# The last routing work of a decoder layer placed inside the first expert tiles, the whole shared part behind the experts, an fp32 router, and late weight parts made on GpSimd

## The chip, the cores and the metric

One Trainium2 chip, one of its cores. The metric is the device time of one execution in microseconds (us), lower is better: 985.77 us before the change, the median of 3 runs (985.54 to 986.13).

## The reference

A decoder layer on 64 sequences of 64 tokens with 128 features (4096 tokens, which are 32 tiles of 128). Three residual blocks, each followed by a layer norm without gain:

```python
x = _layernorm(x + _L0_attn_ref(x, ...))              # gated selective scan, 256 inner channels
x = _layernorm(x + _L0_xattn_ref(ctx_1024, x, ...))   # 16 heads of 64; 64 queries on 128 keys per sequence
x = _layernorm(x + _L0_ffn_ref(x, ...))               # 32 experts, the best 4 per token, and a shared part

# inside _L0_ffn_ref
logits = flat.astype(jnp.float32) @ router_w.T + router_bias
topk_scores, topk_idx = jax.lax.top_k(softmax(logits), 4)      # then divided by their sum
h = silu(flat @ gate_w[e].T) * (flat @ up_w[e].T)              # for each chosen expert e, 128 hidden
out = sum over the 4 of score * (h @ down_w[e].T)
out = out + silu(flat @ sgate_w.T) * (flat @ sup_w.T) @ sdown_w.T   # shared part, 512 hidden
```

All inputs and outputs are float32.

## The kernel before

The kernel is one program with its order written out by hand: each engine has its own list of instructions, and semaphores are all that ties the lists together. An engine (and the queue of DMA issues on SyncE) works strictly in its own order, so a wait holds up everything that stands behind it on that engine. Within a stage all engines run loops of the same steps.

**Mixer** (`mixer_phase`): eight steps of 512 tokens. Matrices for fp32-exact products are split into a high part in the type float32r (a copy on ScalarE, `split_high`, L161) and the rest (a subtraction on VectorE, `split_low`, L164). The splits of the shared gate and up matrices and of the router matrix stand at the end of step k = 1 (L493, L612).

**Attention** (`step` in each engine's function of `back_phase`): 16 steps of four sequences (two token tiles), each of eight units s = 0 to 7. The layer norm of step k's two tiles comes at the end of its projection, one step later, and their routing one step after that, inside other steps: `route_x` (L1018, transpose on TensorE), `route_h` (L1271) and `route_lo` (L1511) split the turned tile into two parts, `route_l` (L1027) makes the logits with two products a tile, `route_add` (L1515) adds bias and the second product, `route_top` and `route_hot` find the best four and write them as ones and zeros. AS is 16, so the last four token tiles are routed as `route_...(AS)` and `route_...(AS + 1)` behind the loop.

**Ranking**. Tokens are handled in two groups of 16 tiles. For a group `rank_all`, `rank_low` (TensorE), `count`, `prefix`, `starts`, `places`, `meet`, `pick` and `slots` (VectorE) turn the ones into a row number for each token and choice, and `experts_of` into the expert of each tile of rows. GpSimd then sends every token tile four times to its rows in memory with an indirect DMA: 64 scatters a group (`scatter`, L622). Group 0 is ranked during attention steps 9 to 11 and its scatters are issued from step 11 on, some per unit (`some`, L1438 and L1458).

**Experts** (`expert_steps`, L842): each group has 96 tiles of rows, worked on in 24 quads of four tiles. A quad takes a load of rows (`take_rows`, L993), four transposes (`turn_rows`, L1177), a copy of the four experts' weights to a fixed place (`staged`, L1769; VectorE reads the experts' numbers from `eid`), gate and up products (`gate_up`, L1186), a silu on ScalarE, a product on VectorE (L1805), the down product (`down_rows`, L1198) and a store. The weights of 16 experts lie where attention had its buffers, so they are loaded after the last attention product (L969). Group 1's quads wait for all 64 scatters of group 1 (L981).

**Shared part** (`turn`, `hidden`, `down`, `shared`): eight groups of four token tiles, q = 0 to 7: four transposes, 24 products of 512 columns, 32 TensorE instructions for the down product. Before the change q = 0 stands between attention and the experts (L1227 to L1239), mixed with the routing of the last two token tiles; q = 1 to 7 (SH0 = 1) stand behind the experts.

**Sum and norm**: after its scatters GpSimd gathers the rows back, 64 gathers a group (`gather`, L628), VectorE adds them with their weights (`weigh`, L1756), then come layer norm and output.

So GpSimd's list from the end of attention on is: layer-norm scales of the last tiles (`spread`), what is left of group 0's scatters, 64 scatters of group 1, 64 gathers of group 0, 64 gathers of group 1 (L1487 to L1502).

## Time and profile before

| What | Value |
| --- | --- |
| median of 3 runs | 985.77 us |
| the profiled execution's own time | 984.86 us |
| its span | 983.0 us |
| TensorE busy | 891.4 us, 91% |
| VectorE busy | 723.5 us, 74% |
| ScalarE busy | 629.8 us, 64% |
| GpSimd busy | 456.1 us, 46% |

The rows come from one execution; the span is what the trace covers, and about 2 us lie around it. Times in the rows are counted from the start of the span. A busy share is an average over stages: the mixer ends near 182 us, attention near 700 us, the experts run from about 719 to 882 us, and the rest is shared part, sum and norm. "PE" is TensorE's products, "PEld" its weight loads, "DVE" VectorE, "ACT" ScalarE, "POOL" GpSimd, "SPq" the queue of SyncE's DMA issues. In brackets stands how long the engine was idle before an instruction and what ended that.

### The profile page before, as it was taken

The page shows a single profiled execution, that of the slowest core. Times are in us where ns is not written, and L with a number is a line of the kernel's source. Part 1 is how long each engine was busy: PE and PEld are TensorE (multiplying, and loading weights), DVE is VectorE, ACT ScalarE, POOL GpSimd, SP SyncE. Part 2 cuts the span into 40 slices and gives each one's busy share as a digit, 9 for nine tenths or more (in the row PEclk, how much of TensorE's full clock was granted, in tenths as well). Part 3 has the DMA queues.
Part 4 walks back from the last instruction along what each step waited for, and adds up shares of the span by engine and source line. Part 5 has one row for each costly group of instructions (what it writes and reads, how often), then busy time and mean ns, then how long its engine had stood idle before and what let it go on. Part 6 is the DMA issues. An engine that isn't in the chain of part 4 may idle for free.

```text
span 983.0 us, 19703 instructions
## 1 busy us (share of the span) xinstructions
PE 891.4 (91%) x5992; PEld 752.1 (77%) x5992; DVE 723.5 (74%) x1762; ACT 629.8 (64%) x1826; POOL 456.1 (46%) x535
## 2 busy tenths in 40 slices
PE   6898998999999999999989999999789979999980
PEld 4565665788888887888877877888679979987870
DVE  3877998766677767777788888889876636785665
ACT  6877887687767776767766766666435535543225
POOL 1001003453444434343435665445267757777774
PEclk9999999999999999999999999999989989999996
DMA  9732300000000000000000050010547757872223
GB/s 284 268 141 96 118 1 12 12 12 3 10 12 12 11 0 11 11 11 2 11 13 12 30 165 28 17 34 33 151 126 222 222 167 200 219 193 52 54 53 113
DMA packets 86919, 77.08 MB, mean 78 GB/s; under 512 B 8768, under 2 KB 76736, under 8 KB 85952
## 3 DMA queue, kind: packets, MB, share of 16 engines
q1 hardware_dynamic: 78656, 59.43, 19.9%
q0 software_dynamic: 8192, 16.79, 6.0%
q8 instruction: 34, 0.56, 0.2%
q14 instruction: 37, 0.30, 0.1%
HBM read 38.44 MB, written 35.65 MB: 75 GB/s over the span
## 4 chain that ended last, share of the span: by engine, by line
PE 47%; issue 17%; DVE 14%; POOL 11%; ACT 9%; DMA 1%; DVEq 0%; ACTq 0%; POOLq 0%
PE PZ L1089 8%; PE PB L935 7%; PE PA L1081 7%; POOL xs_rows L625 6%; PE PU L1053 6%; PE PB L1115 4%; PE PA L1194 2%; ACT probs L1293 2%; PE PZ L1194 2%; PE PU L1204 2%; DVE nmx L1673 2%; POOL got L631 2%; PE PZ L1166 2%; PE PB L1174 2%; PE PA L370 1%
## 5 line engine op out<-in xcount | busy, mean ns | idle before, releaser
L1293 ACT ACTIVATE probs<-PA,nmx 128x128 f32<-128x128 f32 x512 | 181.1, 367 | 145.7 <-DVE nmx L1673 145.5
L1455 POOL TENSOR_TENSOR pnorm<-probs,rec 128x512 f32<-128x512 f32 x90 | 94.5, 1050 | 195.1 <-DVE rec L1716 195.0
L631 POOL DMA_INDIRECT got<-y_rows,rows x128 | 126.7, 990 | 45.6 <-issue 37.2
L1089 PE MATMUL PZ<-pT,kvtok 128*128 128x512 f32 x256 | 133.0, 601 | 15.7 <-DVE pT L1701 15.5
L625 POOL DMA_INDIRECT xs_rows<-xall,rows x128 | 126.0, 985 | 45.6 <-issue 37.1
L935 PE MATMUL PB<-lat_hi,m_parts 128*128 128x256 f32 x492 | 139.5, 346 | 3.7 <-DVE lat_lo L1661 3.3
L1081 PE MATMUL PA<-kvT,qT 128*128 128x128 f32 x1024 | 135.0, 275 | 0.0
L1701 DVE COPY pT<-PB 128x512 f32<-128x512 f32 x128 | 88.1, 689 | 52.3 <-PE PB L1115 51.3
L1081 PEld LDWEIGHTS PA<-kvT,qT 128*128 128x128 f32 x1024 | 125.3, 191 | 0.6 <-issue 0.5
L1053 PE MATMUL PU<-oT_hi,n_parts 128*128 128x256 f32 x512 | 122.4, 302 | 0.4 <-DVE oT_lo L1679 0.2
L1673 DVE TENSOR_REDUCE nmx<-PA 128x4 f32<-128x512 f32 x128 | 87.4, 683 | 30.9 <-PE PA L1081 30.0
L935 PEld LDWEIGHTS PB<-lat_hi,m_parts 128*128 128x128 f32 x492 | 84.2, 188 | 30.9 <-issue 19.5
L1293 ACT ACTIVATION_READ_ACCUMULATOR probs<-PA,nmx 128x1 f32 x512 | 104.7, 205 | 0.0
L1053 PEld LDWEIGHTS PU<-oT_hi,n_parts 128*128 128x128 f32 x512 | 87.6, 189 | 1.4 <-DVE oT_lo L1679 0.7
L1679 DVE TENSOR_TENSOR oT_lo<-PZ,oT_hi 128x512 fp32r<-128x512 f32 x127 | 86.3, 680 | 0.5 <-ACT oT_hi L1307 0.2
L1307 ACT ACTIVATE oT_hi<-PZ 128x512 fp32r<-128x512 f32 x128 | 79.1, 618 | 4.5 <-PE PZ L1089 4.5
L1115 PE MATMUL PB<-ident,pnorm 128*128 128x128 f32 x512 | 77.2, 273 | 2.6 <-POOL pnorm L1455 2.1
L1194 PE MATMUL PA<-x,w_now 128*128 128x128 f32 x384 | 76.9, 283 | 0.9 <-DVE w_now L1784 0.9
L1194 PE MATMUL PZ<-x,w_now 128*128 128x128 f32 x384 | 76.2, 281 | 0.0
L939 ACT ACTIVATE qT<-PB 128x512 f32<-128x512 f32 x123 | 75.0, 610 | 0.0
L1053 PE MATMUL PU<-oT_lo,n_parts 128*128 128x256 f32 x256 | 71.9, 281 | 0.0
L1805 DVE TENSOR_TENSOR hidT<-silu,PZ 128x512 f32<-128x512 f32 x48 | 33.0, 687 | 51.4 <-ACT silu L1357 50.9
(256 smaller groups left out, 2055.1 us busy)
## 6 DMA issues: line engine op xcount, KB each, us to landing
xs_rows<-zero_rows SPq DMA_DIRECT2D x24, 512.0 KB, 5.3
xj<-xs_rows SPq DMA_DIRECT2D x48, 256.0 KB
y_rows<-yj SPq DMA_DIRECT2D x48, 256.0 KB, 2.7
xin<-in_x_dram SPq DMA_DIRECT2D x8, 256.0 KB, 3.1
raw<-in_ctx_dram SPq DMA_DIRECT2D x32, 64.0 KB, 2.3
raw<-xall SPq DMA_DIRECT2D x32, 64.0 KB, 2.1
xs_rows<-xall,rows POOLq DMA_INDIRECT x128
w<-in_L_ffn_gate_w_dram SPq DMA_DIRECT2D x2, 1024.0 KB, 6.4
```

Source lines behind the costliest of these rows:

```text
L625: pl.indirect_dma_start(xs_rows[g][:, :], bass.IndirectOffsetOnAxis(ap=rows[:, k, i:i + 1], axis=0), xall[:, i, :], None).then_inc(s_sc[g] ...
L631: pl.indirect_dma_start(got[:, i % GT * TOPK + k, :], None, y_rows[:, :], bass.IndirectOffsetOnAxis(ap=rows[:, k, i:i + 1], axis=0)).then_ ...
L935: last = pe.matmul(dst[:, j * AT:j * AT + AT], l, r, start=(m == 0), stop=(m == 2))
L1053: last = pe.matmul(psN[:, 0:AT], l, r, start=(hd + j == 0 and m == 0), stop=(hd + j == HEADS - 1 and m == 2))
L1081: last = pe.matmul(psS[u % 2][:, c * P:c * P + P], qT[g][:, b, 2 * c:2 * c + 2, :].rearrange("p h q -> p (h q)"), kvT[p2][:, b * P:b * P + ...
L1089: pe.matmul(psO[u % 2][:, :], kvtok[p2][:, u % AB, :], pt[u % 2][:, :], start=True, stop=True).then_inc(s_O, 1)
L1115: last = pe.transpose(psT[:, c * P:c * P + P], pn[u % 2][:, c, :], t["ident"][:, :])
L1194: last = pe.matmul(dst[j % 2][:, i * P:i * P + P], ws[j * G4 + i][:, lo:lo + P], x4[j % 2][:, i * P:i * P + P], start=True, stop=True)
L1293: act.activation(pr[u % 2][:, c, :], psS[u % 2][:, c * P:c * P + P], ACT.Exp, bias=nmx[u % 2][:, c:c + 1], accum_out=sm[u % 2][:, c:c + 1] ...
L1455: pl.tensor_tensor(pn[u % 2][:, :, :], pr[u % 2][:, :, :], rec[u % 2][:, :].rearrange("p (c o) -> p c o", o=1).broadcast_to([P, 4, P]), AL ...
L1673: dve.tensor_reduce(nmx[u % 2][:, :], psS[u % 2][:, :].rearrange("p (c m) -> p c m", m=P), AX.X, ALU.max, negate=True).then_inc(s_mx, 1)
L1701: dve.tensor_copy(pt[u % 2][:, :], psT[:, :]).then_inc(s_ptc, 1)
```

## The change

1. **First expert quads while the last two token tiles are routed.** Between attention and the experts nothing of the shared part is left. `expert_steps` begins at once, and `route_x`, `route_h`, `route_l`, `route_add`, `route_top`, `route_hot` of AS + 1 and the ranking of group 1 now stand inside its step k = -1 and k = 0, behind `turn_rows`, `staged` and `gate_up` of the first quads on each engine. The expert numbers of group 0 are made during attention (k = 12), those of group 1 at (0, 1).
2. **Row numbers in two pieces.** The first choice's row numbers of group 1 are made for four tiles (`FEW`) at (-1, 3) and for the other twelve at (0, 1), and GpSimd's scatters wait for each piece.
3. **All of the shared part at the end.** SH0 = 0: eight groups q behind the experts; `soften(1)` moves there too.
4. **fp32 router.** One float32 product a tile in place of two float32r products; `route_lo` and one addition go.
5. **Late weight parts on GpSimd.** The splits of the shared gate and up matrices become four operations on GpSimd ahead of its other work; the router matrix needs none.
6. **Smaller ones:** one more scatter of group 0 in each attention step from 11 on; the last three tiles' sums are made in two parts.

```diff
-    rou = temp.sb("router_raw", [P, E])
...
-              ([d[:, :] for d in t["sgT"]], sg), ([d[:, :] for d in t["suT"]], su), ([t["rT"][:, i, 0:E] for i in range(2)], rou)]
-    PREPARED = 14
+              ([d[:, :] for d in t["sgT"]], sg), ([d[:, :] for d in t["suT"]], su)]
+    PREPARED = 11
+    SPLIT = 8
...
-            if early and k == 1:
-                act.wait_ge(s_rest, 16 * len(rest_loads))
-                for i in range(3, 6):
-                    split_high(act, i)
         steady(act, step)
+
+    def parts(pl):
+        pl.wait_ge(s_rest, 16 * len(rest_loads))
+        pl.wait_ge(s_split, 4)
+        late = splits[3:]
+        for (high, low), raw in late:
+            pl.tensor_tensor(high, raw[:, :], t["one"][:, 0:1].broadcast_to(list(high.shape)), ALU.mult).then_inc(s_split, 1)
+        pl.wait_ge(s_split, 4 + len(late))
+        for (high, low), raw in late:
+            pl.tensor_tensor(low, raw[:, :], high.bitcast(F32), ALU.subtract).then_inc(s_split, 1)
...
+            if isinstance(k, int) and k == 1:
+                parts(pl)
...
-SETS = [(4 * g, 4) for g in range(GT // 4)] + [(GT + 2 * p, 2) for p in range(6)] + [(28, 3), (31, 1)]
+SETS = [(4 * g, 4) for g in range(GT // 4)] + [(GT + 2 * p, 2) for p in range(6)] + [(28, 1), (29, 2), (31, 1)]
...
-    SH0 = 1
+    SH0 = 0
...
+    FEW = 4
...
+    def weights_at(n, j, i):
+
+        return (ws3[i] if isinstance(n, int) and n == NB - 1 else ws[j * G4 + i])[:, :]
+
+    def rows_bank(n, j):
+
+        return psQ if isinstance(n, int) and n < NB else eX[j % 2]
+
+    def down_bank(n, j):
+
+        return psN if isinstance(n, int) and n < NB - 1 else eY[j % 2]
...
-        sp.wait_ge(s_Np, LAST)
...
-            pe.wait_ge(s_rl, k - 1)
+            pe.wait_ge(s_rh, k - 1)
             for i in range(2):
-                dst = psX[:, 256 + i * 2 * E:256 + (i + 1) * 2 * E]
-                xh, xl = (x[:, i * P:i * P + P] for x in (x2h, x2l))
-                pe.matmul(dst, xh, t["rT"][:, :, 0:E], start=True, stop=False, skip_group_check=True)
-                last = pe.matmul(dst[:, 0:E], xl, t["rT"][:, 0, 0:E], start=False, stop=True, skip_group_check=True)
+                last = pe.matmul(psX[:, 256 + i * E:256 + (i + 1) * E], x2T[:, i * P:i * P + P], t["rT"][:, :], start=True, stop=True)
...
+                if isinstance(k, int) and (k, s) == (12, 6):
+                    pe.wait_ge(s_h, k)
+                    pe.wait_ge(s_ei, 3)
+                    pe.matmul(psX[0:1, 0:P], eidq[:, 0:1], t["ident"][:, :], start=True, stop=True).then_inc(s_ep, 1)
...
+                if isinstance(k, int) and (k, u) == (-1, 2):
+                    route_x(AS + 1, None)
+                if isinstance(k, int) and (k, u) == (-1, 3):
+                    route_l(AS + 1)
                 gate_up(k, products[0])
                 if len(turns) < 2:
                     down_rows(k, downs[0])
+                if isinstance(k, int) and (k, u) == (-1, 3):
+                    rank_all(1, psT)
+                    rank_low(1)
+                if isinstance(k, int) and (k, u) == (0, 1):
+                    pe.wait_ge(s_ei, 6)
+                    pe.wait_ge(s_incl, 2)
+                    pe.matmul(psT[0:1, P:2 * P], eidq[:, 1:2], t["ident"][:, :], start=True, stop=True).then_inc(s_ep, 1)
 
         steady(pe, step)
         route_x(AS, False)
@@ -1224,30 +1263,9 @@
         route_l(AS)
         project(12)
         project(14)
-        turn(0)
         pe.wait_ge(s_res, AS)
         pe.wait_ge(s_ptc, LAST)
         finish(psT)
-        hidden(0, 0)
-        hidden(0, 1)
-        route_x(AS + 1, None)
-        hidden(0, 2)
-        route_l(AS + 1)
-        hidden(0, 3)
-        rank_all(1, psN)
-        rank_low(1)
-        down(0)
-        pe.wait_ge(s_ei, 6)
-        pe.wait_ge(s_cnt, 2)
-        for g in range(2):
-            last = pe.matmul(psN[0:1, g * P:g * P + P], eidq[:, g:g + 1], t["ident"][:, :], start=True, stop=True)
-        last.then_inc(s_ep, 1)
-
-        pe.wait_ge(s_ee, 2)
-        pe.wait_ge(s_pl, 4)
-        pe.wait_ge(s_sg, 4 * SH0)
-        pe.wait_ge(s_hs, 4 * SH0)
-        pe.wait_ge(s_sh, SH0)
...
+                if isinstance(k, int) and (k, u) == (-1, 2):
+                    route_h(AS + 1)
+                    copy_x2(AS + 1)
                 gate(k, products[0])
                 if len(turns) < 2:
                     copy_down(k, downs[0])
@@ -1379,16 +1396,9 @@
         route_h(AS)
         act.wait_ge(s_Np, LAST)
         act.activation(res[:, :], psN[:, 0:AT], ACT.Copy).then_inc(s_res, 1)
-        turn(0)
-        hidden(0, 0)
-        hidden(0, 1)
-        route_h(AS + 1)
-        copy_x2(AS + 1)
-        hidden(0, 2)
-        hidden(0, 3)
-        soften(1)
...
         turn(SH0)
+        soften(1)
...
-                    some((2, 2, 2, 1, 2, 2, 1, 0)[s])
+                    some((2, 2, 2, 2, 2, 2, 1, 0)[s])
...
-            if j % GT == 0:
-                pl.wait_ge(s_slot, TOPK + j // GT + 1)
+            if j in (0, FEW):
+                pl.wait_ge(s_slot, TOPK + 1 + j // FEW)
+            elif j % GT == 0:
+                pl.wait_ge(s_slot, TOPK + j // GT + 2)
...
-        def route_lo(k):
-            dve.wait_ge(s_rh, k - 1)
-            dve.tensor_tensor(x2l[:, :], psX[:, 0:2 * P], x2h[:, :].bitcast(F32), ALU.subtract).then_inc(s_rl, 1)
...
+        def places_some(lower, n, lo, hi):
+            dve.wait_ge(s_tiles, 10)
+            dve.scalar_tensor_tensor(out=incl[:, :, lo:hi], in0=bt(base[:, :].rearrange("p (e o) -> p e o", o=1), [P, E, hi - lo]),
+                                     scalar=float(P), in1=incl[:, :, lo:hi], op0=ALU.mult, op1=ALU.add).then_inc(s_pl, 1)
+            dve.wait_ge(s_pl, 2 * n + 3)
+            dve.tensor_tensor(place[:, lo:hi, :], lower[:, lo:hi, :], incl[:, :, lo:hi].rearrange("p e t -> p t e"), ALU.add).then_inc(s_pl, 1)
+
+        def slots_some(n, lo, hi):
+            dve.wait_ge(s_pl, 2 * n + 4)
+            dve.tensor_tensor(hit[0][:, lo:hi, :], hot[:, GT + lo:GT + hi, 0:E], place[:, lo:hi, :], ALU.mult).then_inc(s_hit, 1)
+            dve.wait_ge(s_hit, TOPK + n + 1)
+            dve.tensor_reduce(slotf[:, 0, GT + lo:GT + hi], hit[0][:, lo:hi, :], AX.X, ALU.add).then_inc(s_sl, 1)
+            dve.wait_ge(s_sl, TOPK + n + 1)
+            dve.tensor_copy(rows[:, 0, GT + lo:GT + hi], slotf[:, 0, GT + lo:GT + hi]).then_inc(s_slot, 1)
...
+                if isinstance(k, int) and (k, u) == (-1, 2):
+                    route_add(AS + 1)
+                    dve.wait_ge(s_L, AS)
+                    route_top(AS + 1)
+                    route_hot(AS + 1)
+                if isinstance(k, int) and (k, u) == (-1, 3):
+                    count(1, psT)
+                    prefix(1)
+                    starts(1)
+                    dve.wait_ge(s_rk, 4)
+                    places_some(lower, 0, 0, FEW)
+                    slots_some(0, 0, FEW)
+                    experts_of(1)
                 if g is not None:
                     for i in range(G4):
                         weigh(4 * g + i, u)
-                if isinstance(k, int) and k == 0 and u:
-                    meet(u)
-                    pick_b(u)
-                    slots_b(u)
+                if isinstance(k, int) and (k, u) == (0, 1):
+                    expert_numbers(1, psT)
+                    places_some(lower, 1, FEW, GT)
+                    slots_some(1, FEW, GT)
+                if isinstance(k, int) and k == 0 and u > 1:
+                    meet(u - 1)
+                    pick_b(u - 1)
+                    slots_b(u - 1)
+                if isinstance(k, int) and (k, u) == (0, 3):
+                    meet(3)
+                    pick_b(3)
+                    slots_b(3)
...
-        turn(0)
         added(AS, psT)
         stats_f(AS)
         dve.wait_ge(s_fst, 2 * AS)
         aggregate_f()
-        hidden(0, 0)
         normed(AS)
-        hidden(0, 1)
-        route_lo(AS + 1)
-        hidden(0, 2)
-        route_add(AS + 1)
-        dve.wait_ge(s_L, 2 * AS)
-        route_top(AS + 1)
-        route_hot(AS + 1)
-        hidden(0, 3)
-        count(1, psN)
-        prefix(1)
-        starts(1)
-        dve.wait_ge(s_rk, 4)
-        places(1, psX[:, :].rearrange("p (t e) -> p t e", e=E))
-        meet(0)
-        pick(1, 0)
-        slots(1, 0)
-        experts_of(1)
-        shared(0)
-        dve.wait_ge(s_ep, 1)
-        for g in range(2):
-            dve.tensor_copy(eid[:, g * XTG[0]:g * XTG[0] + XTG[g]], psN[0:1, g * P:g * P + XTG[g]]).then_inc(s_ee, 1)
+        lower = psX[:, :].rearrange("p (t e) -> p t e", e=E)
...
-        sums(*ENDS[2])
+        sums(ENDS[2][0], 1)
         scales(1, *ENDS[1])
+        sums(ENDS[2][0] + 1, ENDS[2][1] - 1)
```

The waits `pe.wait_ge(s_wt, 96)` ahead of `expert_steps` on TensorE and `dve.wait_ge(s_wt, 96)` in `staged` (all expert weights there) are in both kernels.

## Rows read from the trace of the kernel before

**Rows 1.** The page, busy time: us, share, instructions.

```profile
PE 891.4 (91%) x5992; PEld 752.1 (77%) x5992; DVE 723.5 (74%) x1762; ACT 629.8 (64%) x1826; POOL 456.1 (46%) x535
```

**Rows 2.** Timeline of POOL: start us, us, engine, line, operation, count, idle before.

```profile
708.25 0.96 POOL L625 DMA_INDIRECT xs_rows<-xall,rows  x1 [0.30 <-issue]
717.68 0.95 POOL L625 DMA_INDIRECT xs_rows<-xall,rows  x1 [8.47 <-DVE rows L1606]
...
798.46 0.96 POOL L625 DMA_INDIRECT xs_rows<-xall,rows  x1 [0.30 <-issue]
806.28 0.99 POOL L631 DMA_INDIRECT got<-y_rows,rows  x1 [6.86 <-DMA y_rows<-yj]
...
970.71 0.99 POOL L631 DMA_INDIRECT got<-y_rows,rows  x1 [0.30 <-issue]
```

**Rows 3.** Timeline of SyncE's DMA issues, 690 to 730 us.

```profile
698.34 3.35 SPq L961 DMA_DIRECT2D w<-in_L_ffn_down_w_dram  x1
```

**Rows 4.** DMA issues from 640 us on: count, KB, us from issue to landing.

```profile
w<-in_L_ffn_down_w_dram SPq DMA_DIRECT2D x1, 1024.0 KB, 10.6
```

**Rows 5.** Timeline of PE, 690 to 800 us.

```profile
719.12 1.18 PE L1183 MATMUL PB<-ident,xj 128*128 128x128 f32 x8 [0.50 <-DVE eid L1843]
...
727.95 1.06 PE L1204 MATMUL PU<-w_now,hidT 128*128 128x128 f32 x8
...
797.87 1.16 PE L1204 MATMUL PU<-w_now,hidT 128*128 128x128 f32 x8 [0.52 <-DVE hidT L1805]
```

**Rows 6.** One stretch: us, busy us of five engines (count), PEclk, DMA share.

```profile
720.00:722.00 2.00, 1.14 (x6) 0.88 (x5) 2.00 (x8) 1.98 (x3) 1.48 (x2) 0.50 0.49 146
```

**Rows 7.** Timeline of DVE, 704 to 720 us.

```profile
704.46 0.60 DVE L1653 TENSOR_SCALAR x2s<-a_h,f_mv,f_rstd 128x128 f32<-128x128 f32 x2
...
707.66 0.22 DVE L1520 TENSOR_TENSOR logits<-PU,rbias 128x64 f32<-128x64 f32 x1
...
710.18 0.68 DVE L1747 TENSOR_TENSOR hsT<-sgs,PZ 128x512 f32<-128x512 f32 x1
...
714.75 1.00 DVE L1591 TENSOR_TENSOR place<-PU,incl 128x512 f32<-128x512 f32 x1
715.79 0.69 DVE L1596 TENSOR_TENSOR hit<-hot,place 128x512 f32<-128x512 bf16 x1
...
717.23 0.17 DVE L1606 CAST rows<-slotf 128x16 uint32<-128x16 f32 x1
...
719.85 2.43 DVE L1784 COPY w_now<-w 128x384 f32 x8 [0.79 <-DVE eid L1843]
```

**Rows 8.** Timeline of PE in the shared part.

```profile
913.44 0.48 PE L1166 MATMUL PA<-sx_hi,sgT_hi 128*128 128x512 f32 x1
...
923.05 0.48 PE L1166 MATMUL PA<-sx_hi,sgT_hi 128*128 128x512 f32 x1
```

**Rows 9.** Timeline of DVE, end of the kernel.

```profile
961.11 0.68 DVE L1754 TENSOR_TENSOR sh<-PB,xall 128x512 f32<-128x512 f32 x1
...
969.21 3.24 DVE L1760 SCALAR_TENSOR_TENSOR sh<-got,wts,sh 128x128 f32<-128x128 f32 x12 [4.15 <-DMA got<-y_rows,rows]
...
973.87 1.51 DVE L1760 SCALAR_TENSOR_TENSOR sh<-got,wts,sh 128x128 f32<-128x128 f32 x4
```

**Rows 10.** Timeline of ACT, end of the kernel.

```profile
972.83 4.72 ACT L1407 ACTIVATE ob<-sh,c_nb,c_rs 128x128 f32<-128x128 f32 x12 [5.15 <-DVE c_nb L1900]
...
980.05 0.49 ACT L1407 ACTIVATE ob<-sh,c_nb,c_rs 128x128 f32<-128x128 f32 x1 [0.43 <-DVE c_nb L1900]
```

**Rows 11.** Timeline of DVE in the mixer.

```profile
23.07 1.29 DVE L533 SCALAR_TENSOR_TENSOR delta<-PA,logd 128x512 f32<-128x512 f32 x2 [2.63 <-ACT logd L489]
...
69.18 0.68 DVE L166 TENSOR_TENSOR sgT_lo<-sgate_raw,sgT_hi 128x512 fp32r<-128x512 f32 x1
```

**Rows 12.** Groups of instructions: count, busy us, mean ns, idle before.

```profile
L1455 POOL TENSOR_TENSOR pnorm<-probs,rec 128x512 f32<-128x512 f32 x90 | 94.5, 1050 | 195.1 <-DVE rec L1716 195.0
```

**Rows 13.** Timeline of DVE in attention step k = 12.

```profile
560.12 0.69 DVE L1701 COPY pT<-PB 128x512 f32<-128x512 f32 x1 [0.68 <-PE PB L1115]
```

88 lines of the change are left out of this document (44 added, 44 removed).

## The prediction

> **What bounds the kernel now.** The busy shares come first [rows 1]: TensorE 91%, GpSimd 46%. By them one would guard TensorE. The chain of waits, read next, says otherwise for the last third, and the timeline of GpSimd shows why [rows 2]: from 717.68 us, where the first row numbers of group 1 release it after 8.47 us of idleness, it issues 64 scatters without a pause to 798.46 (80.78 / 63 = 1.28 us each), waits 6.86 us for the last store of group 0, then gathers 128 times in a row from 806.28 to 970.71. The kernel ends some 12 us after that. So from the moment when the first row numbers of group 1 exist, time passes at GpSimd's pace: **a scatter that starts 1 us later ends the kernel about 1 us later**. TensorE is the second line and runs beside it: group 0's experts are through at 797.87 + 1.16 = 799.03 [rows 5], about when the scatters are. Then the timeline of VectorE at the end [rows 9]: the shared part's last addition is at 961.11, and with the statistics behind it VectorE is free at 965.06, where it waits 4.15 us for gathered rows. That 4.15 us is all the room that TensorE's line has in the tail.
>
> The sum has four terms; times are those of the old trace, as if nothing ahead had moved.
>
> **Mixer: -1.0 us.** VectorE loses three splits that begin at 69.18 [rows 11]; they overlap, so a large one counts 0.6 and the small one 0.1, 1.3 us in all. They stand ahead of the statistics that the row scales of the next step need, on a busy VectorE. GpSimd gets four operations of about 1.05 us each (its row for this size [rows 12]) when the loads are there, near 20 us, where it has nothing else to do, and VectorE there idles 2.63 us waiting for ScalarE [rows 11]. Bounds: -1.3 (all of it counts), and +2.9, if each of the four stops VectorE for its full length (4.2 - 1.3). I take -1.0, by the idle row. The Trainium skill (GPSIMD Engine Reference, Key points) says that GpSimd shares its SBUF interfaces with VectorE and collides with VectorE instructions that have two SBUF inputs, which speaks against this edit: the sum by it would be the +2.9 end. The idleness of 2.63 us is the number that I set against it; no run here shows the collision itself at that place.
>
> **Attention: +0.3 us.** Per step VectorE loses one subtraction of 256 columns (at most the 0.68 of a 512-column one) and one addition of 0.22 us [rows 7]. If VectorE's time counted there, 14 steps would give up to -12.6 us. But in step 12 VectorE waits 0.68 us for TensorE's transposes, between the two places that get shorter [rows 13], so the gain becomes more waiting. TensorE's router products stay four short instructions a pair of tiles. Added: one tiny product for group 0's expert numbers, and one more scatter in each of five steps, on GpSimd, which has room (46%). I take +0.3, bounds -12.6 and +0.5, and count the low end as unlikely for the reason given.
>
> **Routing of the last two tiles: +8.4 us.** This is where the change is decided.
> (a) Its start. Now the last normed rows are ready at 704.46 + 0.60 = 705.06 and the logits' addition is at 707.66 [rows 7], since TensorE has only shared-part products around it. In the changed order TensorE waits first for all expert weights, then for the first load of rows, turns four tiles, and only then comes `route_x`; VectorE copies four weights before `route_add`, behind the same wait. The last weight load is issued at 698.34 and lands 10.6 us later [rows 3, 4], at **708.94**; in the old order that wait is over before anyone reaches it. The rows' load is issued right behind it; its 256 KB are a twelfth of the 3 MB ahead, 0.9 us of the 10.6. So: 709.8 rows there; four transposes 0.6 (eight took 1.18 [rows 5]) and two for the router 0.4: 710.8; ScalarE copies x, then the router's tile, 1.2: 712.0; the next four transposes lie beside that; the product and its handover 0.4 to 1: `route_add` at about 713.0. Bounds: 711.3 (rows land with the weights, the copies hidden) and 713.8 (TensorE at 1.2 GHz). It was 707.66: 5.3 us late. The Trainium skill (DMA: Bandwidth & Descriptors, Queues, rings and completion order) says that an SDMA engine consumes one ring's descriptors in order; by it the rows cannot be there before the weights, by sharing they could be, and the sum would be 0.9 us lower.
> (b) From the addition to the first row numbers. Now 707.66 to 717.23 + 0.17 = 717.40, 9.74 us. Off: the second addition (0.25 with its gap) and one shared-part product (0.68, of which 0.65 counts). On: four weight copies of the second quad, 2.43 / 8 = 0.30 each, 1.2 us [rows 7]. The four ranking operations on 16 tiles (0.69, 1.00, 0.69, 0.69) become four tiles': 3.07 us to about 1.1, since a small one never takes under 0.17. Sum 9.74 - 0.9 + 1.2 - 2.0 = 8.0: first numbers at 721.0, 3.6 us late.
> (c) From the first four tiles to the other twelve. Four scatters last 4 x 1.28 = 5.1 us. Between the pieces VectorE has `experts_of` (0.6), two products (0.69 each), eight weight copies (2.4): free at 725.4. But it first needs the expert numbers of group 1, whose product stands on TensorE behind down(0), turn(3), gate_up(2), down(1), and down(0) needs VectorE's first product at 722.3. A whole quad takes (797.87 - 727.95) / 23 = 3.04 us at full clock [rows 5], these four pieces about 4.0: 726.3; at half clock 730.3. TensorE stood idle before, and where it did so in the old trace the granted clock fell to 0.50 [rows 6], the 1.2 GHz level, so I take the middle, 728.3. Then 0.2 + 2.7 us for twelve tiles: 731.2. The fifth scatter used to start at 717.68 + 4 x 1.28 = 722.8. **GpSimd runs dry and its remaining 60 scatters are 8.4 us late.** Bounds: +4.7 (711.3, full clock, no wait) and +11.
>
> What hides it? Nothing: group 0's last scatters, which now trail to 708.25 [rows 2], go out earlier, but that only lengthens the wait of 8.47 us behind them. Group 0's experts no longer bound: they start earlier and end near 799 while the scatters end at 807.
>
> **Tail: +4.2 us.** The eighth shared group costs TensorE one period, 923.05 - 913.44 = 9.61 us [rows 8], behind the experts, on a line with 4.15 us of room [rows 9]. The last addition goes from 961.11 to 970.7, the next sums from 969.21 to 974.7, +5.5. Summing one tile first (four dependent instructions, 1.51 with one tile at 973.87) in place of three (3.24) gives 1.3 to 1.7 back ahead of ScalarE's 12 norms at 972.83 [rows 10]: +3.8, and what follows costs 0.4. Bounds: 0 (gathers still last, if TensorE finds a shorter period) and +9.6. The extra table load for `soften(1)` lies beside the first products.
>
> **Sum.** -1.0 + 0.3 + 8.4 + 4.2 = +11.9 us on the profiled execution's 984.86, which is 996.8; that execution lies 0.9 under the median of 985.77, so **997.7 us**. Its own range is 994 to 1001: the routing term alone spans -3.7 and +2.6 around its value.
>
> **The rivals.**
> 1. Light delay, 0.20, about 991: (a) to (c) at +4.7, or the tail's term near 0, which is -0.7 + 4.7 + 1 to 4. For it: each handover was taken at its slower middle. Against it: the granted clock of 0.50 after idleness.
> 2. Heavy delay, 0.15 in all, about 1004: TensorE at half clock through all of (c), routing +11, tail +7. For it: rows 6. Against it: most of (b) and (c) is VectorE's time, which does not follow that clock. Here too belongs, with 0.04 by itself, that GpSimd's four operations stop VectorE in the mixer: +2.9 in place of -1.0, 1001.6 us. The rule of the Trainium skill cited above stands for it.
> 3. The other side, faster, 0.13, about 982. Mechanism: the shared group's products leave the routing path, and the weights do not gate it. The point from which it decides is when weights and first rows are there: by 705.06, when the normed rows are ready, rather than 708.94. Then route_add keeps 707.66, the first numbers come 1.7 us early at 715.7 and the rest follow before GpSimd is dry; -1.7, -1.0, and no tail cost if gathers stay last, -2 to -5 in all with the 0.6 us that go ahead of the norm. Against it stands the landing row [rows 4].
> 4. No change, 0.06, 985.8: the tail's 4 us just cancels a gain of that kind.
> 5. The edit in two pieces does not do what it says: the four-tile piece starts GpSimd earlier but it idles before the fifth scatter. That is part of the forecast, no case by itself.
>
> The forecast itself has 0.46. A measurement of this kernel can tell about 0.2% (2 us) from no change. Faster: 0.13. Same: 0.06. Slower: 0.46 + 0.20 + 0.15 = 0.81. The range from 986 to 1004 leaves out the faster case and part of the heavy one.
>
> **What the changed profile would show.** Mixer: no `sgT_lo` on VectorE near 69, and the step after it about 1 us earlier. Routing: VectorE's logits addition of AS + 1 behind its first weight copies, later than 711 in old time; TensorE idle from about 701 to 709. GpSimd: four scatters, then an idleness of 3 to 6 us released by `rows`, the second piece. Then the distance from first scatter to the end: old 983.0 - 717.7 = 265.3 us; the forecast has it at about 274, of which the dry spell is half. Tail: VectorE's last shared addition after the last gather has landed, not before. Wrong, if the logits addition comes before the weight copies' wait ends, if no idleness parts the fourth and fifth scatter, or if VectorE still waits for gathered rows at the end.

## The result: 998.45 us, and the profile after

The changed kernel takes **998.45 us** (median of 4 runs, 994.57 to 999.88), the kernel before 985.65 us beside it; the ratio is 1.0126, 95% interval 1.0094 to 1.0158. Its profiled execution took 999.88 us with a span of 997.8 us, against 984.86 and 983.0. The forecast was 997.7 us, slower, by way of a late routing, a dry spell of GpSimd and a tail that TensorE ends.

The busy shares tell little: TensorE's falls by one point, from 91% [rows 1] to 90% (895.5 us). In the chain of waits that ended last, TensorE's share of the span grows from 47% to 53%, and that of "issue" (an engine waits for nothing that the profile shows) falls from 17% to 9%.

GpSimd's timeline of the kernel after is to be read against [rows 2] (start us, us, engine, line, operation, idle before it and its releaser):

```profile
719.96 1.03 POOL L632 DMA_INDIRECT xs_rows<-xall,rows  x1 [19.11 <-DVE rows L1616]
...
730.35 0.97 POOL L632 DMA_INDIRECT xs_rows<-xall,rows  x1 [5.43 <-DVE rows L1616]
...
813.73 0.99 POOL L638 DMA_INDIRECT got<-y_rows,rows  x1 [6.83 <-DMA y_rows<-yj]
...
976.97 0.95 POOL L638 DMA_INDIRECT got<-y_rows,rows  x1 [0.30 <-issue]
```

The first scatter is at 719.96 where it was at 717.68, then come four of them and the dry spell of 5.43 us. The last scatter and the first gather are 7.5 us late (805.94 for 798.46, 813.73 for 806.28). The last gather is only 6.26 us late (976.97 for 970.71), and the kernel ends 15.2 us later: so something other than the gathers now ends it.

TensorE and VectorE around the first expert quads, kernel after [rows 5, 7]:

```profile
707.50 1.09 PE L1207 MATMUL PB<-ident,xj 128*128 128x128 f32 x4 [8.96 <-DMA w<-in_L_ffn_down_w_dram]
...
711.95 0.63 PE L1218 MATMUL PA<-x,w_now 128*128 128x128 f32 x2
...
714.51 0.38 PE L1058 MATMUL PB<-mask,ones 128*128 128x512 bf16 x1
...
889.57 1.16 PE L1232 MATMUL PU<-w_now,hidT 128*128 128x128 f32 x8 [0.52 <-DVE hidT L1848]
```

```profile
711.18 0.22 DVE L1527 TENSOR_TENSOR logits<-PU,rbias 128x64 f32<-128x64 f32 x1 [2.64 <-PE PU L1049]
...
719.50 0.17 DVE L1616 CAST rows<-slotf 128x4 uint32<-128x4 f32 x1
...
727.13 0.24 DVE L1594 CAST eid<-PB 1x96 int32<-1x96 f32 x1 [3.32 <-PE PB L1256]
...
729.90 0.17 DVE L1616 CAST rows<-slotf 128x12 uint32<-128x12 f32 x1
...
980.99 0.68 DVE L1779 TENSOR_TENSOR sh<-PB,xall 128x512 f32<-128x512 f32 x1
```

TensorE stands still for 8.96 us. The profile names the last weights as what ended this wait, but they came first and the rows second. The weights' issue and its row among the DMA issues (count, KB, us from issue to landing):

```profile
695.58 3.38 SPq L981 DMA_DIRECT2D w<-in_L_ffn_down_w_dram  x1
```

```profile
w<-in_L_ffn_down_w_dram SPq DMA_DIRECT2D x1, 1024.0 KB, 10.9
```

The weights landed at 695.58 + 10.9 = 706.5 us. The semaphore of the first load of rows, for which TensorE also waits, is complete at 707.40 in the trace, 0.9 us later, and TensorE starts at 707.50. The 16 gate and up products of the first quad then run at 0.63 us a pair (a granted clock of 0.50 from 707.5 to 714 us, which is 1.2 GHz; pairs of the second quad take 0.39 at 2.4 GHz), and the counting product (`ones`, 714.51) stands behind them. Between the two pieces VectorE waits 3.32 us for the expert numbers.

The end of the kernel after, ScalarE [rows 10]:

```profile
981.11 6.26 ACT L1417 ACTIVATE ob<-sh,c_nb,c_rs 128x128 f32<-128x128 f32 x16 [7.55 <-DVE c_nb L1920]
988.06 4.72 ACT L1417 ACTIVATE ob<-sh,c_nb,c_rs 128x128 f32<-128x128 f32 x12 [0.50 <-DVE c_nb L1920]
...
995.29 0.49 ACT L1417 ACTIVATE ob<-sh,c_nb,c_rs 128x128 f32<-128x128 f32 x1 [0.43 <-DVE c_nb L1920]
```

The wait of 4.15 us for gathered rows [rows 9] is gone. The last shared addition ends the kernel, with ScalarE's norms behind it.

**A yardstick.** Runs of one kernel differ by up to 7 us (b_pieces2 below: 976.83 to 983.86), and part of it comes from TensorE's clock in the first 57 us. Two kernels whose instructions are the same up to 50 us show it. One stretch of the kernel before (us; busy us of TensorE, its weight loads, VectorE, ScalarE and GpSimd; granted clock; DMA):

```profile
20.00:57.00 37.00, 31.42 (x140) 22.23 (x138) 25.56 (x33) 29.61 (x36) 0.00 (x0) 0.95 0.68 240
```

The same stretch of experiment b_one below:

```profile
20.00:57.00 37.00, 33.35 (x147) 23.83 (x146) 26.50 (x34) 28.73 (x37) 0.00 (x0) 0.86 0.66 237
```

With a granted clock of 0.86 in place of 0.95 (and 0.91 in place of 1.00 in the 20 us ahead of it), VectorE's second scan of step 1 starts at 64.27 us in place of 61.88. The mean alone doesn't set that time: b_pieces below has 1.00 and 0.95 like the kernel before, and its scan starts at 59.97. Its clock is 1.00 from 48 to 52 us, where the kernel before has 0.63, and there lies TensorE's work for which VectorE waits next (3.40 us in b_pieces, 5.06 before). So traces are compared from that scan's start. "Gathers" and "end" below are the first gather's and the last norm's start behind it. One kernel profiled twice (b_pieces and b_pieces2) gave 739.9 and 739.0, 911.8 and 911.0, so differences under 1 us say nothing. Each ratio is to runs of the kernel before that were measured beside it.

| kernel | median us | ratio to before (95%) | scan at | gathers | end |
|---|---|---|---|---|---|
| before | 985.65 | | 61.88 | 744.4 | 918.2 |
| after | 998.45 | 1.0126 (1.0094 to 1.0158) | 62.49 | 751.2 | 932.8 |
| a_ahead | 986.55 | 1.0006 (0.9985 to 1.0027) | 61.60 | 740.4 | 921.9 |
| a_start | 995.83 | 1.0097 (1.0067 to 1.0127) | 62.58 | 750.8 | 930.4 |
| a_one | 996.67 | 1.0101 (1.0064 to 1.0138) | 64.40 | 749.6 | 930.7 |
| a_tail | 993.53 | 1.0090 (1.0063 to 1.0118) | 62.66 | 750.6 | 925.2 |
| b_pool | 980.63 | 0.9948 (0.9927 to 0.9969) | 64.13 | 741.7 | 916.2 |
| b_one | 981.14 | 0.9947 (0.9930 to 0.9964) | 64.27 | 741.7 | 915.8 |
| b_fp32 | 986.17 | 0.9998 (0.9984 to 1.0012) | 62.77 | 745.0 | 918.6 |
| b_both | 982.74 | 0.9964 (0.9949 to 0.9980) | 63.24 | 742.0 | 915.9 |
| b_pieces | 979.38 | 0.9941 (0.9926 to 0.9955) | 59.97 | 739.9 | 911.8 |
| b_pieces2 | 980.17 | 0.9937 (0.9914 to 0.9959) | 62.88 | 739.0 | 911.0 |
| c_best | 983.79 | 0.9983 (0.9969 to 0.9996) | 60.13 | 741.8 | 914.2 |
| d_swap | 981.38 | 0.9954 (0.9938 to 0.9970) | 59.92 | 739.9 | 913.1 |

By it the change costs 932.8 - 918.2 = 14.6 us. That divides into -2.3 us for the mixer and the fp32 router (b_both's end), +9.2 us up to the first gather (751.2 - 742.0, the routing), and +7.7 us behind it (181.6 us from the first gather to the end, 173.9 in b_both). Of the 7.7 us, 1.6 are not the change's work: in the profiled execution TensorE's granted clock falls once more near 960 us, as a_start below shows by contrast. The medians, 12.8 us apart, are nearer to the rest.

### The profile page after: what moved, and what is told of

It reads as the page before. It is cut to its first block, busy times and chain, and to the rows that moved or that the text cites. A ratio compares the mean times of both kernels' runs of the same rounds, so it can differ in the third digit from the quotient of the medians.

```text
span 997.8 us, 19668 instructions
## 1 busy us (share of the span) xinstructions
PE 895.5 (90%) x5992; PEld 755.4 (76%) x5992; DVE 715.0 (72%) x1732; ACT 629.9 (63%) x1823; POOL 459.3 (46%) x539
## 4 chain that ended last, share of the span: by engine, by line
PE 53%; DVE 14%; ACT 12%; issue 9%; POOL 8%; DMA 2%; SPq 1%; DVEq 0%; ACTq 0%; POOLq 0%
PE PZ L1105 8%; PE PB L955 7%; PE PA L1097 7%; POOL xs_rows L632 6%; PE PU L1069 5%; PE PB L1131 4%; PE PB L1194 3%; PE PA L1218 2%; PE PZ L1218 2%; PE PU L1232 2%; ACT probs L1311 2%; PE PZ L1186 2%; PE PA L372 2%; DVE nmx L1700 2%; PE PA L1186 2%
```

## The experiments

**a_ahead: the whole routing of the last two tiles ahead of the weights' wait.** From the kernel after:

```diff
         finish(psT)
+        route_x(AS + 1, None); route_l(AS + 1); rank_all(1, psT); rank_low(1)
         pe.wait_ge(s_wt, 96)
         expert_steps(pe, expert_step)      # these calls go from steps (-1, 2), (-1, 3)
 # VectorE, ahead of its expert steps:
+        route_add(AS + 1) ... count(1, psT); prefix(1); starts(1); places(1, lower)
+        meet(0); pick(1, 0); slots(1, 0); experts_of(1)       # 16 tiles in one piece
```

> The changed kernel, with the whole routing of the last two token tiles (transposes, fp32 router product, addition, choice, ranking, places, first row numbers of all 16 tiles in one piece) ahead of the wait for the expert weights on TensorE, ScalarE and VectorE; the expert quads behind it. Theory 1 (the routing waits behind the weights, and GpSimd paces all that follows): logits addition near 703.4 us in place of 711.18, row numbers near 712.2, 64 scatters without a gap, the last issued near 793 in place of 805.9; the last experts and the end come 10 to 13 us earlier, 986 to 989 us. Theory 2 (TensorE is the bound and the late routing is only beside it): the first quad's products start 2 to 3 us later than in the changed kernel, and the time stays within 2 us of its 998.5.

Measured: 986.55 us, 12 us less than the kernel after. VectorE's and GpSimd's timelines of a_ahead:

```profile
702.65 0.22 DVE L1522 TENSOR_TENSOR logits<-PU,rbias 128x64 f32<-128x64 f32 x1 [2.32 <-PE PU L1049]
712.18 0.17 DVE L1626 CAST rows<-slotf 128x16 uint32<-128x16 f32 x1
```

```profile
713.17 1.03 POOL L632 DMA_INDIRECT xs_rows<-xall,rows  x1 [13.47 <-DVE rows L1626]
801.97 0.99 POOL L638 DMA_INDIRECT got<-y_rows,rows  x1 [6.84 <-DMA y_rows<-yj]
```

Theory 1 holds (712.2 expected, 712.18 measured; 10 to 13 us expected, 11.9 by the medians and 10.9 by the yardstick). The edit changes two things at once, the place and the pieces; a_one below has the second alone, at 1 to 1.6 us. Yet the kernel is not faster than before: its end is 181.6 us behind the first gather, as in the kernel after. The tail's price stands apart from the routing's.

**a_start: only the start of the routing ahead of the wait.** The same diff with `route_x`, `route_l`, `route_add`, `route_top` and `route_hot` alone.

> The changed kernel, with only the start of that routing (transposes, router product, addition, choice of experts) ahead of the wait for the weights; ranking and row numbers stay behind the first quad's products on TensorE. Theory 1 says what gates the row numbers is everything that stands ahead of them behind the weights' wait, so the start alone brings little: TensorE's counting product moves from 714.51 to about 713 us, the first row numbers from 719.5 to about 718, the time by -1 to -2 us, 996.5 to 997.5. The working of my prediction, which charged 5.3 us to the start by itself, says -5 us, near 993.5.

Measured: 995.83 us, and by the yardstick the first gather 0.4 us earlier. VectorE's timeline of a_start:

```profile
703.81 0.23 DVE L1524 TENSOR_TENSOR logits<-PU,rbias 128x64 f32<-128x64 f32 x1 [2.31 <-PE PU L1049]
...
714.61 0.69 DVE L1563 COPY cnt<-PB 128x512 f32<-128x512 f32 x1 [4.72 <-remote]
719.17 0.17 DVE L1613 CAST rows<-slotf 128x4 uint32<-128x4 f32 x1
```

The addition came 7.4 us earlier (703.81 for 711.18), the row numbers 0.33 us (719.17 for 719.50), and even that is not more than chance: a_tail below, where nothing was edited up to here, has its row numbers 656.3 us behind the scan, a_start 656.6, the kernel after 657.0. VectorE waits 4.72 us with the ones ready, for the counting product, which stands on TensorE behind the first quad's half-rate products. Neither number was right: less than the -1 to -2 of theory 1, far from the -5 that a start counted by itself would give. A term of a chain is worth what the next one leaves: here a second gate lay right behind the first.

The medians still differ by 2.6 us, and the ends by 2.4 by the yardstick. Most of it, 1.6 us, lies in the tail, where nothing was edited: from the experts' last product to the last shared addition are 91.42 us in the kernel after and 978.68 - 888.81 = 89.87 in a_start. The granted clock shows why. A stretch of the kernel after, and the same of a_start:

```profile
960.00:964.00 4.00, 4.00 (x18) 3.56 (x17) 2.58 (x9) 0.60 (x1) 3.09 (x4) 0.57 0.19 49
```

```profile
960.00:964.00 4.00, 4.00 (x36) 3.91 (x35) 2.79 (x9) 0.46 (x1) 3.09 (x4) 1.00 0.19 49
```

With 0.57 in place of 1.00 TensorE does half the instructions in these 4 us. a_ahead has the same fall at that place of its tail, a_one a similar one, a_tail none. What sets it off stays open: TensorE had been idle for 1.75 us at 957 us, just ahead of it, and a_start has the same 1.75 us without a fall.

**a_one: the first row numbers in one piece, at the same place.**

```diff
-                    places_some(lower, 0, 0, FEW)
-                    slots_some(0, 0, FEW)
+                    places(1, lower); meet(0); pick(1, 0); slots(1, 0)
```

> The changed kernel, with the first row numbers of group 1 made for all 16 tiles in one piece, at the place of the first piece; nothing else moves. Theory 1 (GpSimd's dry spell of 5.43 us ahead of the fifth scatter counts): the first scatter 2 us later (near 722), no gap, the fifth near 727 in place of 730.35, the end 3 to 3.5 us earlier, about 995. Rival (the earlier first scatters are worth as much as the gap costs, or TensorE's first down product, held back 2 us more, decides): within 1 us of 998.5, or up to 2 us later.

Measured: 996.67 us. GpSimd's timeline of a_one (its scan stands at 64.40, so 1.9 us go off for comparison):

```profile
724.93 1.03 POOL L632 DMA_INDIRECT xs_rows<-xall,rows  x1 [21.55 <-DVE rows L1630]
814.03 0.99 POOL L638 DMA_INDIRECT got<-y_rows,rows  x1 [6.87 <-DMA y_rows<-yj]
```

The gap is gone and the first gather is 1.6 us earlier by the yardstick (1.0 against a_tail, which has the kernel after's routing), a third to a half of the 3 to 3.5 us expected, since the one piece took 10.1 us behind the addition (713.82 to 723.95) in place of 8.3. The direction holds, by little: cut in two with other work in between, the edit loses.

**a_tail: a lighter shared part.** The first three groups use one gate and one up product per chunk in place of three.

```diff
+                products = ((wh, xh), (wh, xl), (wl, xh))[:1 if q < 3 else 3]
```

> The changed kernel, with part of the shared network left out: in the first three of its eight groups of four tiles the gate and up products are one product in place of three (16 products of about 0.235 us less for each group, some 11 us of TensorE). Theory 1 (the shared groups behind the experts are the last line, the gathers end 3 us before it): the wait for gathered rows comes back on VectorE, and the end falls to what the last gather at 977.9 us allows, as in the kernel before 8.4 us behind it: 986 to 987 us of span, so 9 us less than the 995.3 of the last ScalarE norm; the time about 989. My prediction's working (the eighth group costs 4.2 us): 4 us less, about 994. Rival (gathers or the order of the sums at the end decide): within 1 us of 998.5.

Measured: 993.53 us, 4.9 us less than the kernel after. The tail is 6.9 us shorter (from the first gather to the end 174.7 us, 181.6 in the kernel after); 1.6 of them are the clock's, which does not fall here, so the edit is worth 5.3. VectorE, GpSimd and ScalarE of a_tail at the end:

```profile
973.61 0.68 DVE L1780 TENSOR_TENSOR sh<-PB,xall 128x512 f32<-128x512 f32 x1
```

```profile
978.19 0.95 POOL L638 DMA_INDIRECT got<-y_rows,rows  x1 [0.30 <-issue]
```

```profile
987.90 0.49 ACT L1418 ACTIVATE ob<-sh,c_nb,c_rs 128x128 f32<-128x128 f32 x1 [0.42 <-DVE c_nb L1921]
```

From the last shared addition to the last norm are 14.29 us, and 14.30 in the kernel after. From the last gather to the last norm were 9.34 us in the kernel before (970.71 to 980.05); 978.19 + 9.34 = 987.53. So both lines end here within 0.4 us of each other: the shared line still ends the kernel, and the gathers would take over right below it. Of the some 11 us that TensorE was spared 5.3 came out; it now idles for 4.30 us ahead of 903.40, among other places, waiting for VectorE. Theory 1 is right in kind (the shared line is the last), but its size is not: the median is near the 994 that my prediction's working gave and far from theory 1's 989, and the wait for gathered rows, which it expected back, just missed.

**b_pool, b_one, b_fp32, b_both: the early parts alone, from the kernel before.** b_pool moves the three late splits to GpSimd; b_one adds nothing to GpSimd and moves two of the three to an idle place, with the third left where it was; b_fp32 changes only the router; b_both has b_pool's move (of the two splits left) and the fp32 router.

```diff
 # b_one, VectorE, step k = 1, ahead of `if back:` (ScalarE's copies likewise)
+            if early and k == 1:
+                split_low(dve, 3, 5)      # shared gate
+                split_low(dve, 5, 6)      # router
```

> The kernel before, with only the three late splits (shared gate, shared up, router; high and low parts) moved from ScalarE and VectorE to GpSimd at step 1. Theory 1 (the splits make GpSimd's last row-scale product start at 77.14 us, inside VectorE's scan of 76.77 to 79.06, where it takes 1.92 us in place of 0.20, and all of ScalarE waits behind it): that record is 0.20 again, TensorE's idleness of 3.01 us at 88.38 goes, the time is 3 to 3.5 us less, about 982.5. Theory 2 (the 1.3 us of VectorE's work are the price): -1.3 us, about 984.5. Theory 3 (GpSimd's work stops VectorE through a shared port): +1 to +4 us.

> The kernel before, with two of the three late splits (shared gate 0.6 us, router 0.1 us) done on the same engines at an idle place one step earlier, VectorE while it waits 5.06 us for TensorE near 52 to 57 us; the shared up split (0.6 us) stays at its old place. No GpSimd work is added. Theory 1 (a threshold: what counts is whether GpSimd's last row-scale product starts ahead of VectorE's scan at 76.77): it starts near 76.4, just ahead of the scan, and nearly all of the 3 us comes, about 982.5 to 983.5. Theory 2 (VectorE's work by its length): half, 0.7 of 1.3 us, about 985.

> The kernel before, with only the fp32 router: one fp32 product a tile in place of split products, no subtraction for the low part of x2, one addition of logits in place of two, the router's split gone from the mixer. Theory 1 (VectorE's saved time in attention steps only becomes more waiting for TensorE): attention's length stays within 0.5 us; the mixer gets 0.1 us; the two routings behind attention each get 0.2 to 0.7 us; the time -0.5 to -1.5 us, about 984.8. Rival (VectorE's 0.9 us in each of 14 steps count): -5 to -12 us.

> The kernel before, with both parts: late splits of the shared weights on GpSimd, and the fp32 router. The order of routing, shared group and experts stays as it was before. Theory 1: the sum of the parts, -3.5 to -4.5 us, about 981.5; with it the reordering at the end of attention and in the tail must account for all of the rest, 998.5 - 981.5 = 17 us. Rival (parts overlap or the gain is lost in the waits for stores and gathers): no less than 984.

Measured: b_pool -5.4 us and b_one -4.9 us by the medians against the 986.07 beside them (-2.0 and -2.4 by the yardstick), on both sides of the 3 us or so that theory 1 gave; b_both -3.3 and -2.3, less than the 3.5 to 4.5 expected. b_fp32 shows no change (986.17 us, +0.4 by the yardstick): the -0.5 to -1.5 us of its theory 1 did not show, and the rival of -5 to -12 us falls. What happens is in two timelines of the kernel before, GpSimd and VectorE in the mixer:

```profile
76.02 1.04 POOL L292 TENSOR_TENSOR rstd<-ve,mhalf 128x4 f32<-128x4 f32 x1
77.14 1.92 POOL L294 TENSOR_TENSOR nb<-mn,rstd 128x4 f32<-128x4 f32 x1
```

```profile
76.77 2.29 DVE L586 TENSOR_TENSOR_SCAN xs<-dA,dBu 128x1024 f32<-128x1024 f32 x1
...
85.64 1.29 DVE L533 SCALAR_TENSOR_TENSOR delta<-PA,logd 128x512 f32<-128x512 f32 x2 [2.42 <-ACT logd L489]
```

GpSimd's product of four columns starts 0.37 us inside VectorE's scan and ends with it, at 77.14 + 1.92 = 79.06 = 76.77 + 2.29. That VectorE is merely busy is not the cause. Two steps later, still in the kernel before, the same product (first line, GpSimd) starts inside a VectorE product of which one input, PB, lies in PSUM (second line), and takes 0.20 us:

```profile
116.69 0.20 POOL L294 TENSOR_TENSOR nb<-mn,rstd 128x4 f32<-128x4 f32 x1
```

```profile
116.35 1.23 DVE L581 TENSOR_TENSOR dBu<-PB,us 128x1024 f32<-128x1024 f32 x1 [1.26 <-PE PB L340]
```

In b_one the first two again:

```profile
78.83 0.20 POOL L294 TENSOR_TENSOR nb<-mn,rstd 128x4 f32<-128x4 f32 x1
```

```profile
79.17 2.29 DVE L591 TENSOR_TENSOR_SCAN xs<-dA,dBu 128x1024 f32<-128x1024 f32 x1
...
85.79 1.29 DVE L535 SCALAR_TENSOR_TENSOR delta<-PA,logd 128x512 f32<-128x512 f32 x2 [0.16 <-ACT logd L493]
```

0.34 us ahead of the scan it takes 0.20 and is over when the scan starts. ScalarE no longer waits 2.14 us for it, VectorE's wait for `logd` falls from 2.42 to 0.16, and TensorE's of 3.01 us to 0.77. The other split of 0.6 us stayed where it was, and b_one gains as much as b_pool: a threshold, not a length. (The medians' gaps are 3 us larger than the yardstick's. With six runs each, at differing clocks in the first 57 us, I don't read more than the yardstick's 2 to 2.5 us from them; why they are larger stays open.) Theory 2 (half) falls, and so does theory 3: b_pool's GpSimd operations of 1.03 to 1.29 us near 20 us left VectorE's wait for `logd` there at 2.63 us, as in the kernel before [rows 11]. The Trainium skill (SBUF — State Buffer, Who interferes with whom) says that a VectorE instruction with two inputs in SBUF contends with a GpSimd instruction that reads SBUF, that the lock is exclusive, and that the order of issue decides who blocks; these rows agree where GpSimd comes second. Where VectorE comes second they show no block: GpSimd's operation `rstd` runs from 76.02 to 77.06, over the scan's start at 76.77, and the scan takes its usual 2.29 us.

**b_pieces, c_best: a kernel faster than both.** b_pieces is b_both with the two pieces back to back and the last sums split as in the change; c_best also puts the routing ahead of most of the shared group's products.

```diff
 # b_pieces, VectorE
-        places(1, psX...); meet(0); pick(1, 0); slots(1, 0)
+        places_some(lower, 0, 0, FEW); slots_some(0, 0, FEW)
+        places_some(lower, 1, FEW, GT); slots_some(1, FEW, GT)
 # c_best, TensorE
-        hidden(0, 0); hidden(0, 1); route_x(AS + 1, None); hidden(0, 2); route_l(AS + 1); hidden(0, 3); rank_all(...); rank_low(1)
+        hidden(0, 0); route_x(AS + 1, None); hidden(0, 1); route_l(AS + 1); hidden(0, 2); rank_all(...); rank_low(1); hidden(0, 3)
 # VectorE: hidden(0, 2); hidden(0, 3) now stand between the two pieces
```

> The kernel before with late splits on GpSimd and the fp32 router, its order kept (one shared group and the routing of the last two tiles ahead of the experts), and two parts of the change taken over that the weights' wait doesn't touch: the first row numbers of group 1 in a piece of 4 tiles and a piece of 12 right behind it on VectorE, and the last sums split into one tile and two. Theory 1 (GpSimd paces the rest; a second piece right behind the first leaves no dry spell): first scatter 2 us earlier, no gap ahead of the fifth, gathers start 1.5 to 2 us earlier than with both parts alone, and the single tile ahead gives 1 us at the end: about 2.5 us under that kernel, near 980. Rival (the load of group 1's rows and the last store are paced by something else, the gathered rows end last anyway): no difference from 982.7.

> The kernel of the run beside it, with the routing of the last two tiles placed ahead of the shared group's products, piece by piece, on TensorE, ScalarE and VectorE (only the first of the group's four hidden chunks stands ahead of the transposes). Theory 1: logits addition about 1 us earlier and the first row numbers 2 to 3 us earlier than in the kernel beside it's base, gathers start 1 us earlier than in the run beside it, near 979. Rival (the shared group's down products now stand later and hold back the first expert quad, and group 0's last store takes over as the gathers' releaser): the same as the run beside it or 1 us later.

b_pieces: **979.38 us**, 6.1 us under the kernel before measured beside it. GpSimd and VectorE of b_pieces:

```profile
710.72 1.01 POOL L632 DMA_INDIRECT xs_rows<-xall,rows  x1 [6.62 <-DVE rows L1606]
...
715.99 1.01 POOL L632 DMA_INDIRECT xs_rows<-xall,rows  x1 [0.30 <-issue]
...
799.83 0.99 POOL L638 DMA_INDIRECT got<-y_rows,rows  x1 [7.09 <-DMA y_rows<-yj]
```

```profile
962.62 1.51 DVE L1773 SCALAR_TENSOR_TENSOR sh<-got,wts,sh 128x128 f32<-128x128 f32 x4 [5.02 <-DMA got<-y_rows,rows]
```

The fifth scatter follows the fourth after 0.30 us, the gathers start 2.1 us earlier than in b_both, and the split sums, where gathered rows do come last, give another 2.0. In c_best the logits' addition and the first row numbers are no earlier than in b_pieces (0.4 and 0.2 us later behind the scan), and the first gather, expected 1 us earlier, is 1.9 us later. Its shared products begin after 1.90 us of idleness (0.94 in b_pieces), and from 698.43 us they run at 1.2 GHz for some three microseconds. Then the late down product (712.01, 705.79 in b_pieces) holds the first quad back, whose transposes start at 718.57 (714.82 in b_pieces). TensorE and GpSimd of c_best:

```profile
697.86 0.50 PE L1170 MATMUL PA<-sx_hi,sgT_hi 128*128 128x512 f32 x1 [1.90 <-DVE sx_lo L1753]
...
698.84 0.63 PE L1170 MATMUL PZ<-sx_hi,suT_hi 128*128 128x512 f32 x1
...
712.01 5.46 PE L1178 MATMUL PB<-sdT,hsT 128*128 128x128 f32 x32 [4.41 <-DVE hsT L1760]
...
718.57 1.10 PE L1187 MATMUL PB<-ident,xj 128*128 128x128 f32 x8 [0.57 <-DVE eid L1855]
```

```profile
801.95 0.99 POOL L638 DMA_INDIRECT got<-y_rows,rows  x1 [9.51 <-DMA y_rows<-yj]
```

The wait for the last store grew from 7.09 to 9.51 us: the rival's mechanism was right, and its size (up to 1 us) too small. c_best is 4.4 us slower than b_pieces by the medians and 2.4 by the yardstick.

**d_swap and b_pieces2: the collision once more.** The step in which attention's first statistics come in has the same long record in every kernel.

```diff
+            if not turn and front:
+                row_moments(dve, k)
             if out:
                 gated(dve, k)
-            if late:
+            if late and not (not turn and front):
                 row_moments(dve, k)
```

> The best kernel so far (late splits on GpSimd, fp32 router, first row numbers in two pieces back to back, split last sums; 979.4 us) with one swap: in the mixer step in which attention's first row statistics come in, VectorE makes the four row moments ahead of the gating product, not behind it. No work is added or removed. Theory 1 (a GpSimd product that starts inside VectorE's scan lasts until the scan's end): in the trace of that kernel the row-scale product starts at 149.20 us, inside the scan of 149.02 to 151.31, takes 2.10 us in place of 0.20, and ScalarE waits 2.03 us for it. With the swap it starts near 148.9, ahead of the scan, takes 0.20, ScalarE's wait goes, and the end comes 1.5 to 2 us earlier against VectorE's scan near 60 us: 909.8 to 910.3 us from that scan's start to the last norm's start, in place of 911.8. Rival (the long record was a slow operation of its own, or ScalarE's wait is covered by a later one): the record stays at 2.1 us, or it goes and the distance stays within 0.4 us of 911.8.

> The best kernel so far again, unchanged, beside the swap on the same chip, so that their difference is not one between chips: 979.4 us as before, within 1.5; 911.8 us from the scan near 60 us to the last norm, within 0.4.

The swap missed its aim. GpSimd and VectorE of d_swap:

```profile
149.06 2.19 POOL L295 TENSOR_TENSOR nb<-mn,rstd 128x4 f32<-128x4 f32 x1
```

```profile
148.97 2.29 DVE L598 TENSOR_TENSOR_SCAN xs<-dA,dBu 128x1024 f32<-128x1024 f32 x1
```

The product started 0.18 us inside the scan in b_pieces, and 0.09 us inside it here, and lasted to its end (151.25 and 151.26). So what this collision costs was not measured. Together with b_one it bounds the threshold all the same: 0.34 us ahead of the scan, and over when it starts, is free, and 0.09 us behind its start costs the whole rest of it. b_pieces2 repeats b_pieces (980.17 us). d_swap is no gain: 981.38 us beside it, and its end is 913.1 us behind the scan where the two have 911.8 and 911.0. The cause of this difference stays open; against b_pieces all of it came behind the first gather.

## Why the prediction came out as it did

The sign, the total, and the mechanisms of routing and tail held: 997.7 us forecast, 998.45 measured, +11.9 forecast against +12.8 by the medians and +14.6 by the yardstick, of which 1.6 are a fall of the clock. The mixer's mechanism was wrong, and a term of the tail was mis-sized the other way.

- **Mixer, -1.0 forecast, -2.0 to -2.4 measured** (b_both, b_pool, b_one at the end; -2.4 to -2.7 at the first gather). The failed step is "1.3 us in all": VectorE's 1.3 us were not the price. They pushed a GpSimd product of 0.20 us over the start of VectorE's scan, and its 1.92 us then stood ahead of all of ScalarE. The cue was in the trace of before: of eight records of this product six take 0.20 us, one 1.92 and one 2.10. I had counted a GpSimd collision at up to +2.9, by its stopping VectorE; it went the other way round, and the old place paid for it.
- **Attention, +0.3 forecast.** b_fp32 has +0.4 at its end and no change by the medians. VectorE's busy time from 157 to 695 us falls from 415.07 to 407.86 us there, and the end does not follow: its shorter work did become waiting, as said.
- **Routing, +8.4 forecast, +9.2 measured.** By its own steps, each from the scan's start: the addition 711.18 - 62.49 = 648.7 us against b_both's 706.56 - 63.24 = 643.3, +5.4 (5.3 forecast); the first row numbers 719.50 and 716.11, +4.1 (3.6); the fifth scatter 730.35 and 721.61, +9.5 (8.4), with a dry spell of 5.43 us where 3 to 6 was said. Also the 0.9 us for rows queued behind the weights is there: weights at 706.50, rows at 707.40. The Trainium skill (DMA: Bandwidth & Descriptors, Queues, rings and completion order) says that each SDMA engine consumes the descriptors of a ring in order and that a semaphore's increment lands only after that engine's earlier writes, so that the rows could not be complete first; this trace agrees. What the sum did not see is that its parts are not separable (a_start): "(a) its start" taken away alone brings 0.4 us or nothing.
- **Tail, +4.2 forecast, +7.7 measured.** The largest step held: the eighth shared group costs one period, 9.61 us. From the experts' last product to the last shared addition are 961.11 - 880.88 = 80.23 us with seven groups, and 89.87 with eight in a_start, 9.6 more. The kernel after has 91.42, 1.6 more still, by the fall of the clock near 960 us, which is in no term. The last full periods are longer, 11.62 us, since TensorE waits there for VectorE, whose gate product stands behind the sums of gathered rows; but there are two of them with seven groups (928.98 to 940.59 is one) and two with eight, so the added one is an early one. TensorE of the kernel after:

```profile
947.25 0.49 PE L1186 MATMUL PZ<-sx_hi,suT_hi 128*128 128x512 f32 x1 [1.75 <-DVE hsT L1772]
958.87 0.50 PE L1186 MATMUL PZ<-sx_hi,suT_hi 128*128 128x512 f32 x1 [1.75 <-DVE hsT L1772]
```

  The missed step is "summing one tile first ... gives 1.3 to 1.7 back". Behind the last shared addition ScalarE has all 32 norms to do, 6.26 + 4.72 + 1.26 + 0.49 = 12.7 of 14.3 us, so how the sums are cut hardly matters: 18.94 us there became 14.30, which is the 4.15 us of room and 0.5 more. Where gathered rows end last, the same cut is worth 2.0 us (b_pieces). A further 1.3 us, in no term of the sum, came in group 1's experts (811.18 to 889.57 us, 803.78 to 880.88 before). In the nine kernels with the old order this stretch varies by 1.6 us by itself, so its cause stays open.

Of the signs named ahead, the dry spell came, TensorE's idleness too (698.54 to 707.50), and the wait for gathered rows was gone; from the first scatter to the end of the span are 277.8 us, where about 274 was said.

The rivals: the faster case needed weights and rows when the normed rows are ready, which is at 701.49 us in the kernel after, and they came at 706.50 and 707.40. The port collision was real and lay elsewhere. That the total came so near is in part luck: the mixer gained more than its term, and the tail cost more than its own.

## What to carry to other kernels

A piece of work moved behind a wait is priced by everything that then stands between it and its consumer, not by its own start: list what is queued ahead of each later step, and expect a second gate behind the first. An extra turn of a loop costs the period of the turn that is added, which need not be that of the last ones: count how many turns of each kind there are before and after. Before a term is called mis-sized, compare its stretch in several kernels: here a fall of the granted clock in one execution looked like 1.6 us of cost. And look through the records of a short, frequent instruction for a single long one: when it ends exactly with another engine's instruction, moving 0.6 us of unrelated work may be worth 2 us.
